# Causal attention in pairs of heads: which maximum stands beside which score, where the sums are normalised, and score banks of the last step

**Trace summary.** How to read it: one execution, slowest core, us unless ns; L and a number is a source line. 1 busy time by engine, 2 the same in 40 slices (tenths; PEclk the granted TensorE clock), 3 DMA queues, 4 the chain that set the end, 5 groups by cost and what they waited for, 6 DMA issues and landing times. The chain is left out here.

```text
span 2863.5 us, 48102 instructions
## 1 busy us (share of the span) xinstructions
PE 2437.9 (85%) x15160; PEld 1716.5 (60%) x15160; DVE 1848.7 (65%) x4223; ACT 1457.1 (51%) x3253; POOL 573.5 (20%) x739
## 2 busy tenths in 40 slices
PE   6699999999999998587756685999999999999970
PEld 5543333333333332476626175888899999999970
DVE  5497777787777760577653835333477777777753
ACT  3346666776676664244331102322377777777740
POOL 0001111111111110367651733700000000000017
PEclk9868888897898885688868885999999999999985
DMA  4531131112311100100001014301166655555535
GB/s 167 170 46 23 24 46 23 23 24 29 40 24 24 24 2 13 46 21 15 1 10 26 0 49 161 116 23 58 44 201 195 199 198 197 194 195 194 194 123 153
DMA packets 147133, 237.21 MB, mean 83 GB/s; under 512 B 14209, under 2 KB 82833, under 8 KB 143809
## 3 DMA queue, kind: packets, MB, share of 16 engines
q1 hardware_dynamic: 125904, 204.45, 25.6%
q0 software_dynamic: 6144, 16.79, 1.8%
q10 hardware_dynamic: 14960, 14.42, 1.5%
HBM read 174.69 MB, written 49.81 MB: 78 GB/s over the span
## 5 line engine op out<-in xcount | busy, mean ns | idle before, releaser
L688 ACT ACTIVATE probs<-ps_s 128x512 f32<-128x512 f32 (+3 forms) x1280 | 601.7, 534 | 300.0 <-PE ps_s L761 289.3
L620 DVE TENSOR_REDUCE maxes<-ps_m 128x1 f32<-128x512 f32 x768 | 501.6, 683 | 196.3 <-PE ps_m L744 195.3
L744 PE MATMUL ps_m<-k_stack,q_stack 48*128 48x512 f32 (+3 forms) x1280 | 462.4, 467 | 54.8 <-DVE att L643 35.4
L761 PE MATMUL ps_s<-q_stack,k_stack 50*128 50x512 f32 (+3 forms) x1280 | 465.6, 470 | 18.5 <-ACT probs L688 14.7
L761 PEld LDWEIGHTS ps_s<-q_stack,k_stack 50*128 50x128 f32 x1280 | 234.4, 212 | 395.9 <-ACT probs L688 319.9
L776 PE MATMUL ps_o<-probs,v_stack 128*32 128x512 f32 (+3 forms) x2560 | 388.2, 645 | 6.9 <-ACT o_sb L696 6.3
L2022 ACT ACTIVATE moe_silu<-ex_ps_g 128x256 f32<-128x256 f32 (+3 forms) x376 | 158.0, 420 | 318.5 <-PE ex_ps_u L142 188.7
L744 PEld LDWEIGHTS ps_m<-k_stack,q_stack 48*128 48x128 f32 x1280 | 241.1, 212 | 87.4 <-DVE att L643 41.8
L591 POOL TENSOR_SCALAR_AFFINE_SELECT probs<-probs 128x128 f32<-128x128 f32 (+1 forms) x320 | 115.9, 362 | 875.7 <-ACT probs L688 875.7
L140 PE MATMUL ex_ps_y<-moe_dnh,moe_hh 128*128 128x256 f32 (+1 forms) x880 | 271.2, 308 | 0.0
L1972 DVE TENSOR_TENSOR moe_h<-moe_silu,ex_ps_u 128x256 f32<-128x256 f32 (+1 forms) x329 | 153.1, 465 | 157.6 <-ACT moe_silu L2022 154.2
(11 more groups left out here) (234 smaller groups left out, 4914.6 us busy)
## 6 DMA issues: line engine op xcount, KB each, us to landing
moe_up<-in_w_up SPq DMA_DIRECT2D x80, 768.0 KB, 6.5
moe_up<-in_w_up SPq DMA_DIRECT2D x40, 512.0 KB, 6.3
moe_dn<-in_w_down SPq DMA_DIRECT2D x40, 512.0 KB, 3.7
moe_dn<-in_w_down SPq DMA_DIRECT2D x40, 384.0 KB, 3.2
slots_in<-moe_zero SPq DMA_DIRECT2D x39, 256.0 KB, 2.1
moe_rows<-slots_in SPq DMA_DIRECT2D x39, 256.0 KB, 5.5
slots_out<-moe_y ACTq DMA_DIRECT2D x39, 256.0 KB, 6.7
q_k_hi<-qkh SPq DMA_DIRECT2D x8, 1024.0 KB, 4.2
```

The source lines that it names most:

```text
L620: dve.reduce_max(out, scored, AX.X).then_inc(max_used, 1)
L688: act.activation(probs[:, n % (3 * TPC), q0:], ps_s[:, n % 3, q0:], ACT.Exp, scale=SCALE)\
L744: pe.matmul(bank(("max", i * PT + x))[:, 0:w], q_st[u][at:at + STACK, t * P:(t + 1) * P], k_st[u][at:at + STACK, c * CT:c * CT + w], start ...
L761: pe.matmul(ps_s[:, n % 3, q0:], k_st[u][at:at + SCORED, kt * P:(kt + 1) * P], q_st[u][at:at + SCORED, c * CT + q0:(c + 1) * CT], start=Tr ...
```

**Starting point.**

| what | value |
|---|---|
| median of 3 runs | 2861.36 us (2860.08 to 2867.32) |
| the profiled execution | 2865.23 us, its span 2863.5 us |
| mean granted PE clock over the span | 0.864 |
| PE busy | 2437.9 us (85%) |
| DVE busy | 1848.7 us (65%) |
| ACT busy | 1457.1 us (51%) |
| maxima, plain reduction (L620) | 768 on 128x512, 501.6 us, 683 ns each |
| exponentials (L688) | 1280, 601.7 us |
| maxima on the diagonal (L616) | 512, 238.2 us |

**Task.**

```python
def _L0_attn_ref(x, qkv_w, qkv_b, out_w, out_b):      # x: (2, 2048, 256)
    qkv = (x @ qkv_w + qkv_b).reshape(b, s, 3, h, hd)   # h = 16, hd = 16
    q, k, v = (qkv[:, :, 0], qkv[:, :, 1], qkv[:, :, 2])
    logits = jnp.einsum('bqhd,bkhd->bhqk', q, k)
    logits = jnp.where(causal_mask, -jnp.inf, logits) * scale
    att = jax.nn.softmax(logits, axis=-1)
    out = jnp.einsum('bhqk,bkhd->bqhd', att, v).reshape(b, s, d)
    return out @ out_w + out_b
```

**Patch.** The diff has three parts. A score tile on the diagonal now gets beside it a maximum tile on the diagonal of the same width; the remaining maxima follow in order. The reciprocal and the product that normalise a head's sums stand after the last maximum of round 2 (and 18), where the ring has their bank, instead of after the first and second maximum of round 3 (and 19). In the last step, in which the ring has no maxima, every second score tile takes its bank from the ring.

```diff
--- before.py
+++ after.py
@@ -425,7 +425,21 @@
 
 SCORES = [t for r in range(ROUNDS) for t in tiles_of_round(r)]
 OF_HEAD = [x for x, t in enumerate(SCORES) if t[0] == 0], [x for x, t in enumerate(SCORES) if t[0] == 1]
-MAX_OF = {x: (side, *MAXES[n]) for side in range(2) for n, x in enumerate(OF_HEAD[side])}
+
+
+def max_beside(x, rest):
+
+    side, c, kt, _ = SCORES[x]
+    if kt // TPC == c:
+        t = c * TPC + TPC - 1 - kt % TPC
+        return side, t, c, (t % TPC + 1) * P
+    return side, *next(rest[side])
+
+
+OFF_DIAGONAL = [(t, c, w) for t, c, w in MAXES if c < t // TPC]
+REST = [iter(OFF_DIAGONAL) for _ in range(2)]
+MAX_OF = {x: max_beside(x, REST) for x in range(PT)}
+assert all(sorted(MAX_OF[x][1:] for x in OF_HEAD[side]) == MAXES for side in range(2))
 FIRST = [of[0] for of in OF_HEAD]
 END = [of[-1] + 1 for of in OF_HEAD]
 DIAGONALS = [x for x in range(PT) if MAX_OF[x][1] // TPC == MAX_OF[x][2]]
@@ -437,8 +451,11 @@
     ring = []
     for i in range(PAIRS + 1):
         for r in range(ROUNDS):
-            if i < PAIRS:
-                ring += [("max", i * PT + r * TPC + k) for k in range(TPC)]
+            for x in range(r * TPC, (r + 1) * TPC):
+                if i < PAIRS:
+                    ring.append(("max", i * PT + x))
+                elif x % 2:
+                    ring.append(("score", (i - 1) * PT + x))
             if r == 0 and i:
                 ring.append(("turned", 2 * i - 1))
             if r == 2 and i > 1:
@@ -453,6 +470,9 @@
 RING = ring_of_maxima()
 PLACE = {entry: at for at, entry in enumerate(RING)}
 BANKS = 4
+SCORE_RING = [n for n in range(PAIRS * PT) if ("score", n) not in PLACE]
+PLACE_OF_SCORE = {n: at for at, n in enumerate(SCORE_RING)}
+BANKS_OF_SCORES = 3
 
 STACK = 3 * HD
 SCORED = STACK + 2
@@ -486,7 +506,7 @@
         ones = sb("att_ones", [1, CT])
         onesr = sb("att_onesr", [1, 1, CT], FR)
         ps_m = pb("ps_m", [P, BANKS, CT])
-        ps_s = pb("ps_s", [P, 3, CT])
+        ps_s = pb("ps_s", [P, BANKS_OF_SCORES, CT])
         ps_o = pb("ps_o", [P, CT])
         FINAL = SEQ // P * SELW
 
@@ -513,6 +533,11 @@
 
         def bank(entry):
             return ps_m[:, PLACE[entry] % BANKS, :]
+
+        def bank_of_score(n):
+            if ("score", n) in PLACE:
+                return bank(("score", n))
+            return ps_s[:, PLACE_OF_SCORE[n] % BANKS_OF_SCORES, :]
 
         def turned(n):
             return bank(("turned", n))[0:SEQ // P, 0:P]
@@ -655,17 +680,15 @@
                                 maximum_of_head(i - 1, 1)
                             if r == 1 and k == 0 and before:
                                 low(i - 1, 1)
-                            if r == 3 and k == 0 and old:
+                            if r == 2 and k == 3 and old:
                                 reciprocals(2 * (i - 2) + 1)
-                            if r == 3 and k == 1 and old:
                                 normalise(2 * (i - 2) + 1)
                             if r == 16 and k == 0 and now:
                                 maximum_of_head(i, 0)
                             if r == 17 and k == 0 and now:
                                 low(i, 0)
-                            if r == 19 and k == 0 and before:
+                            if r == 18 and k == 3 and before:
                                 reciprocals(2 * (i - 1))
-                            if r == 19 and k == 1 and before:
                                 normalise(2 * (i - 1))
                 for i in range(PAIRS + 1):
                     step(i)
@@ -685,7 +708,7 @@
                     act.wait_ge(s_ps, n + 1 + START)
                     if n >= 3 * TPC and x % TPC == 0:
                         act.wait_ge(pv_done, n // TPC - 2 + START)
-                    act.activation(probs[:, n % (3 * TPC), q0:], ps_s[:, n % 3, q0:], ACT.Exp, scale=SCALE)\
+                    act.activation(probs[:, n % (3 * TPC), q0:], bank_of_score(n)[:, q0:], ACT.Exp, scale=SCALE)\
                        .then_inc(p_ready, 1)
 
                 def copy_first(p, group):
@@ -730,6 +753,8 @@
                         kind, n = RING[PLACE[entry] - BANKS]
                         if kind == "max":
                             pe.wait_ge(max_used, n + 1 + START)
+                        elif kind == "score":
+                            pe.wait_ge(p_ready, n + 1 + START)
                         elif kind == "turned":
                             pe.wait_ge(m_lo, n + 1 + START)
                         else:
@@ -756,9 +781,11 @@
                     n = p * PT + x
                     if x == FIRST[side]:
                         pe.wait_ge(mrow_in[side], (p + 1) * 32 + START)
-                    if n >= 3:
-                        pe.wait_ge(p_ready, n - 2 + START)
-                    pe.matmul(ps_s[:, n % 3, q0:], k_st[u][at:at + SCORED, kt * P:(kt + 1) * P],
+                    if ("score", n) in PLACE:
+                        bank_is_free(("score", n))
+                    elif PLACE_OF_SCORE[n] >= BANKS_OF_SCORES:
+                        pe.wait_ge(p_ready, SCORE_RING[PLACE_OF_SCORE[n] - BANKS_OF_SCORES] + 1 + START)
+                    pe.matmul(bank_of_score(n)[:, q0:], k_st[u][at:at + SCORED, kt * P:(kt + 1) * P],
                               q_st[u][at:at + SCORED, c * CT + q0:(c + 1) * CT], start=True, stop=True).then_inc(s_ps, 1)
 
                 def times_v(p, r):
```

**Predicted.** DVE was taken to set the pace at full clock, PE at half clock. Some 120 us off 15 steps (135 us gross) and 15 us off the last step gave 2726 us, range 2670 to 2830 us.

**Effect.** Run time went down by 4.6%.

The kernel after takes 2730.6 us (median of 4 runs, 2726.43 to 2733.2) against 2860.72 us of the kernel before in the same comparison, a ratio of 0.9539 with a 95% interval of 0.9519 to 0.9559: 130 us less. The profiled execution has a span of 2724.7 us, 138.8 us less than before, with the same 48102 instructions.

The account below looks back on a forecast made before the run.

Parts of the forecast that it names:

- The main cause: In each step PE's two pauses at the sums' bank bring the clock down; without them most of the slow stretch goes.
- The pauses shrink to little: PE's two stalls a step, 1.13 to 1.30 us, nearly vanish: directly 2.4 us a step, 36 us in 15 steps.
- A step of 49.5 us: Each step falls from 58.5 us: DVE's 43.6 us over 0.94 is 46.4 us, plus some 3 us waits on sums.
- The gross term: In the 15 steps, 9 us less each, 135 us in all; 120 us likeliest, since part of the slow stretch may remain.
- Equal widths are worth something only at half clock: Equal widths side by side take narrow tiles off PE's path, worth something only at half clock; no size given.
- The last step gains 15 us: Last step, at 0.50 with PE full: more banks alone help little; 15 us, half of a held clock's gain.
- The way to the other side: Rounds 16 to 19: DVE's waits idle PE, clock falls, 67 us lost, 36 us given back; slower by over 0.3%: 0.07.

**Why the prediction was right.**

The forecast was 2726 us in a range of 2670 to 2830 us, and the kernel took 2730.6 us, 130 us less than before. The reason that it gave for most of the gain was right; it misjudged one part of the change, and some terms by a little, and that the sum came within 5 us is in part luck. Below, a step is one of the kernel's passes of 20 rounds, 58.5 us long before and 50.6 us after.

**The main cause.** Before, PE stood still twice a step for 1.1 to 1.3 us, because a maximum needed the bank of a head's sums and the normalisation came only after two more maxima on DVE. The forecast said that the clock falls in consequence and that this costs more than the wait. That is shown: with the kernel before left as it was and 1.16 us of useless matrix products put into each pause, the granted clock in the steps rose from 0.86 to 0.99 and the time fell to 2767.02 us, a ratio of 0.967 (0.9632 to 0.9707). A step lost 5.2 us by that, of the 7.9 us that the change gives. The two pauses themselves, 1.30 and 1.13 us, are 2.4 us more, which adds up to 7.6 of 7.9 us. With only the normalisation moved, and no product added, the clock rose to 0.98 and the kernel took 2753.59 us. In the kernel before each of the 21 falls of the clock between 200 and 935 us begins within 2.7 us of the end of one of 24 such pauses. The Trainium skill, page TensorE: Matmul & The Clock Gate, section "HAM oscillation — how this bites in real kernels", tells of a kernel whose clock falls anew at each of its waits for data, of some 3 to 5 us. The trace agrees that the clock falls behind waits that recur, but here waits of 1.13 to 1.31 us were enough, and three of the 24 had no fall behind them.

What stays open is why the pauses cost so much in that kernel. With two pauses of 1.06 us a step put into the kernel after, the clock was low for 61 us in that stretch, not for 205 us.

**The pauses shrink to little.** Right: PE's waits on the normalisation, 24.4 us in 20 waits between 250 and 850 us, are gone. In exchange DVE waits 26.2 us for the sums, 1.1 us each time, or 2.2 us a step; the forecast had taken 3 us. What DVE waits for PE's maxima fell by more in that stretch, from some 140 to 25.6 us.

**A step of 49.5 us.** Measured 50.6. The forecast took a window of 60 us (640 to 700) for a step, and read from it 43.6 us of DVE work and a clock of 0.80, so 40% of the time at half clock. Over 750 us the clock was 0.86, so 28%, and DVE was busy 574.31 us, which is 44.8 us in a step of 58.5. With 44.8 for 43.6 the same sum gives 50.5 us (44.8 / 0.943 + 3). With the terms of the kernel after, 45.5 us of DVE work (674.63 of 750 us) and 2.2 us of waits, it gives 50.5 us too, so the sum was sound and the DVE work was the term that it had too small. The gross term, 135 us for 15 steps, was then cut to 120 us for a slow stretch that might remain; the steps gave 119.4 us. That this fits so closely is luck: the cut was not worked out, and it made up for DVE work that had been read too low as well as for the four falls that were left, 20 us at the lower clock.

**Equal widths are worth something only at half clock.** Wrong as a forecast of what this part does. Equal widths put into the kernel before, and nothing else, brought it to 2760.08 us, a ratio of 0.9628 (0.9598 to 0.9659), nearly what moving the normalisation alone brings (2753.59 us, 0.961). The step that failed was to ask only what narrow tiles save on PE. They also changed what DVE does on the way to the release of the sums' bank: in round 19 a maximum of 128 columns, 0.23 us, stands between the reciprocal and the product, where one of 512, 0.63 us, had stood, and in round 3 the maximum ahead of the reciprocal is narrow. The pause fell from 1.2 to 0.5 us in the mean, and the clock held at 0.98. So either of the two parts is enough to keep the clock, and they do not add: by their ratios, of 2860.72 us, 106 us for the widths alone, 112 us for the order alone, and 115 us for both without the score banks of the last step (0.9598). Beside the new order, with the clock held, the widths take 0.5 us off a step (51.0 to 50.5), and the intervals of the two ratios overlap; there the forecast holds.

**The last step gains 15 us.** It gained 17.9 us, but the size is luck. The forecast said that more banks alone help little, and counted half of what a held clock would give. With the first two parts and the score tiles of the last step in three banks, the clock still fell on the way into that step and stayed at half, and the step took 76.9 us, as before (77.3). With the banks of the ring it takes 59.4 us: at half clock a round is some 0.35 us shorter, and, worth more, the clock comes back within the step. So the gain is mostly one of the clock, but it was the banks that brought it; how was not isolated.

**The way to the other side**, in which DVE's new waits leave PE idle, the clock falls for longer and the kernel ends near 2928 us, did not come about: between 250 and 850 us no wait of PE is longer than some 0.2 us. It is not idle, though: with two pauses of 1.06 us a step put into the kernel after, the clock fell to 0.96, the step grew by 4.0 us, and the kernel took 2784.4 us.

**What to carry to other kernels.**

Where PE changes between its two clock levels within a loop, look at what it did just before a fall: a wait of a microsecond may cost more than its length (here 2.4 us of waits in a step went with 5.2 us more at the lower clock), and one can test that without moving anything, by filling the wait with products that change no result. When an entry of a ring is released by an engine with other work in its queue, put the release where the ring has the entry, and count all the work that stands between. Two parts of a change that remove the same wait don't add, so each part is to be timed alone before it is given credit; and a clock or a load is to be read over several whole periods, not from one window of about one.

**What the runs showed of the hardware.**

- A PE that is busy is not sure of the higher clock. With only the normalisation moved, the clock in the last step was 0.50 while PE was busy 9.7 to 10.0 of each 10 us (965 to 1005 us); with products put into the pauses of the kernel before, the same step, with the same three banks, ran at 1.00 with PE busy 9.04 of 10 us (990 to 1000 us). The level at which the step is entered seems to matter; no run isolated it.
- Pauses of 0.5 to 0.6 us, once or twice a step, left the clock at 0.98 to 1.00; pauses of 1.06 us twice a step gave 0.96, and the pauses of 1.2 us of the kernel before 0.86. These kernels differ in more than the pause, and the kernel after, with no such pause, is at 0.98 too, so the numbers are no scale.
